# Cross-attention and feed-forward layer on one core: products of the last group in halves, weight transposes of the first group in other units

## The chip, the cores and the metric

The kernel runs on one core of one Trainium2 chip. Its engines are TensorE (matrix products, PE in the profile), VectorE (DVE), ScalarE (ACT), GpSimd (POOL) and SyncE (SP, which issues DMAs); they have queues of their own and meet at semaphores. The metric is the device time of one execution in microseconds (us), smaller is better.

## What is computed

One transformer layer, without its self-attention. `x` and `ctx` are 32 sequences of 64 tokens with 512 features; the features split into 16 heads of 8 by 4 channels (H, dk, M), with a softmax of its own for each channel of a head.

```python
x = x + xattn(layernorm(x), ctx)          # q from x, k and v from ctx
x = x + ffn(layernorm(x))

# xattn
qh, kh, vh = (interfere(proj(t, W, b)) for ...)    # linear layer, then a small mix of channels
scores  = einsum('bhqdm,bhkdm->bhqkm', qh, kh) / sqrt(dk)
weights = softmax(scores, axis=3)
out     = einsum('bhqkm,bhkdm->bhqdm', weights, vh)
return out @ Wo.T + bo

# ffn
out = h @ W.T + b
probs = softmax(h @ gate_w.T + gate_b)             # four ranks 8, 16, 32, 64: take the best
final = (h @ A[:r].T @ B[:, :r].T) of the chosen rank r
return out + final
```

## The kernel before

The tokens are worked off in 8 groups of 4 sequences (256 tokens, two tiles of 128 rows). A group has 8 units, one for each half of a sequence's heads. In `iteration` of the tensor queue a unit is, in this order: the fills of its first slot; `probs_v` (o_ps: the probabilities of the unit before, times the values); the transposition of the maxima (`turn`, L1221); the fills of its second slot; the scores that go into the exponential (`s_exp`, L1234 and L1235); the scores of the next unit for the maxima (`s_max`, L1189); the transposition of the unit's output (`turn_o`, L1179).

VectorE, in the same unit: the reduction of `s_max` to maxima (L966), the low part of the turned output (`turn_lo`, L759), what the first slot's fills need, the shift (L975, L979, two roundings of the negative maximum), the division of o_ps (`out_norm`, L915, L917), then `norms` (statistics and roots of a layer norm), `masks` (copies of the next sequence's keys and queries with channels zeroed, L781 and L787), and at last what the second slot's fills need. ScalarE evacuates fills, applies the norms and does the exponential (L649). GpSimd makes k_top and q_top (`round_qk`, L442, L447) for the maxima of later sequences, the sums `y = x1 + bf` (L501) and the roots of the usual groups.

All other products and transposes are *fills*. They go through two PSUM banks in turn, in the order of their names, and a fill waits until the one two places before it has been drained. Matrices are split in a high and a low part, so that each product is three matmuls for each of four blocks of 128 rows (`three`, L1069). The names: `c0 c1` and `x0 x1` are transposes of the next group's context and normalized rows, `k0` to `k3` and `q0 q1` the projections of the next group, `v0 v1` the values of the own group (needed from units 1 and 5), `o0 o1` the output products of the group before (their sum with x gives x1), `h0 h1` the transposes of x1 after the second norm, `f0 f1` the first columns of the feed-forward product with the gate, `xt0 xt1` the routed low-rank rows, `f2 f3` the other columns. `W..` in group 0 are transposes of Wo and Wf.

Three tables, `SLOTS`, `ZERO_SLOTS` and `LAST_SLOTS`, say which fills stand in which slot of which unit; all queues read them, so they set the order everywhere. The group before is finished in the next one; the last group also begins its own end early (`O0`, `H0` for its first tile), and what is left stands behind the loop (`AFTER`): o1, h1, xt0, xt1 and the second columns in attention banks. The layer norms of the last group run on VectorE alone (`ln_rstd`, L687 to L704): variance, a shift and a subtraction for the first guess of the root, three Newton steps.

## Time and profile before

| | us |
|---|---|
| median of 3 runs | 573.12 |
| lowest, highest run | 570.22, 576.61 |
| profiled execution, its own time | 569.01 |
| its span, first to last instruction | 567.2 |

| engine | busy us | share of the span |
|---|---|---|
| TensorE, matmuls | 513.5 | 91% |
| TensorE, weight loads | 452.1 | 80% |
| VectorE | 394.0 | 69% |
| ScalarE | 195.4 | 34% |
| GpSimd | 194.1 | 34% |

The mean granted clock of TensorE is 0.973 of its 2.4 GHz. The busy shares are means over the whole span; a wait inside one unit is seen only in the waits and in the timeline. Matmuls are pipelined: in a timeline the distance of two starts is what one costs, not its duration.

### The profile page before, as it was taken

The page shows a single profiled execution, that of the slowest core. Times are in us where ns is not written, and L with a number is a line of the kernel's source. Part 1 is how long each engine was busy: PE and PEld are TensorE (multiplying, and loading weights), DVE is VectorE, ACT ScalarE, POOL GpSimd, SP SyncE. Part 2 cuts the span into 40 slices and gives each one's busy share as a digit, 9 for nine tenths or more (in the row PEclk, how much of TensorE's full clock was granted, in tenths as well). Part 3 has the DMA queues.
Part 4 walks back from the last instruction along what each step waited for, and adds up shares of the span by engine and source line. Part 5 has one row for each costly group of instructions (what it writes and reads, how often), then busy time and mean ns, then how long its engine had stood idle before and what let it go on. Part 6 is the DMA issues. An engine that isn't in the chain of part 4 may idle for free.

```text
span 567.2 us, 13877 instructions
## 1 busy us (share of the span) xinstructions
PE 513.5 (91%) x5918; PEld 452.1 (80%) x5918; DVE 394.0 (69%) x957; ACT 195.4 (34%) x380; POOL 194.1 (34%) x296
## 2 busy tenths in 40 slices
PE   3888799799999999999999999999999999868965
PEld 3887688688987898888888898789888888757855
DVE  4677657668776676766866867667676787676645
ACT  1632533234423442244314442344224431241210
POOL 0324620538142543156034804263315612050010
PEclk9988999899999999999999999999999999987997
DMA  6811001002001200110010300120010001000001
GB/s 209 302 39 37 2 22 55 2 2 76 1 1 39 76 1 3 38 40 38 1 39 1 76 2 2 38 75 3 2 38 1 2 1 40 1 1 1 2 37 39
DMA packets 12629, 19.65 MB, mean 35 GB/s; under 512 B 3540, under 2 KB 3540, under 8 KB 12568
## 3 DMA queue, kind: packets, MB, share of 16 engines
q1 hardware_dynamic: 9928, 13.52, 7.3%
q10 hardware_dynamic: 2640, 5.24, 2.6%
q8 instruction: 47, 0.77, 0.6%
q14 instruction: 14, 0.11, 0.1%
HBM read 14.57 MB, written 4.19 MB: 33 GB/s over the span
## 4 chain that ended last, share of the span: by engine, by line
PE 74%; DVE 11%; ACT 7%; DMA 4%; issue 2%; POOL 0%; SPq 0%; DVEq 0%; ACTq 0%; POOLq 0%
PE fill L1069 40%; PE s_exp L1235 11%; PE o_ps L1173 9%; ACT prob L649 4%; PE s_exp L1234 3%; PE turn L1221 2%; DVE actT_lo L759 2%; PE turn L1179 2%; DMA c_in<-in_ctx_dram 2%; DMA v_blk<-in_L_xattn_Wv_dram 2%; PE s_max L1189 2%; DVE cT_lo L759 2%; PE fill L1144 1%; DVE shift L979 1%; PE s_exp L1069 1%
## 5 line engine op out<-in xcount | busy, mean ns | idle before, releaser
L649 ACT ACTIVATE prob<-s_exp 128x1024 f32<-128x1024 f32 x64 | 65.6, 1025 | 157.4 <-PE s_exp L1235 157.2
L442 POOL TENSOR_TENSOR k_top<-qk,chan_mask 128x1024 fp32r<-128x1024 f32 x32 | 67.9, 2122 | 133.1 <-ACT qk L547 122.0
L966 DVE TENSOR_REDUCE top<-s_max 128x16 f32<-128x1024 f32 x64 | 78.1, 1220 | 43.5 <-PE s_max L1189 43.5
L1235 PE MATMUL s_exp<-qk_masked 64*128 64x128 f32 x1024 | 93.4, 301 | 0.0
L1235 PEld LDWEIGHTS s_exp<-qk_masked 64*128 64x128 f32 x1024 | 80.3, 191 | 1.0
L1173 PEld LDWEIGHTS o_ps<-v_blk,prob 128*64 128x64 f32 x2048 | 65.8, 139 | 17.7 <-issue 8.9
L1173 PE MATMUL o_ps<-v_blk,prob 128*64 128x18 f32 x2048 | 72.1, 213 | 4.7 <-ACT prob L649 4.6
L1234 PE MATMUL s_exp<-shift,pick 64*128 64x128 bf16 x512 | 58.9, 220 | 6.1 <-DVE shift L979 6.0
L547 ACT ACTIVATE qk<-fill,bqk 128x256 f32<-128x256 f32 x64 | 28.6, 472 | 84.4 <-PE fill L1069 84.4
L975 DVE TENSOR_SCALAR shift<-turn 128x128 bf16<-128x128 f32 x64 | 18.5, 288 | 48.8 <-PE turn L1221 48.8
L501 POOL TENSOR_TENSOR x_y<-x_y,bf_row 128x512 f32<-128x512 f32 x16 | 20.0, 1277 | 91.6 <-DVE x_y L853 69.0
L560 ACT ACTIVATE v_blk<-fill 64x256 f32<-64x256 f32 x64 | 24.7, 387 | 73.5 <-PE fill L1069 72.9
L461 POOL TENSOR_TENSOR half_vr<-rstd 128x2 f32<-128x2 f32 x39 | 13.9, 356 | 86.1 <-DVE rstd L718 84.1
L1234 PEld LDWEIGHTS s_exp<-shift,pick 64*128 64x128 bf16 x512 | 27.2, 96 | 20.2 <-DVE shift L979 8.2
L1069 PE MATMUL fill<-cT_hi,wT_k_hi 128*128 128x256 f32 x128 | 38.7, 303 | 4.4 <-DVE cT_lo L759 3.7
L781 DVE TENSOR_TENSOR qk_masked<-qk,chan_mask 128x1024 f32<-128x1024 f32 x32 | 41.8, 1306 | 0.0
L1069 PE MATMUL fill<-actT_hi,wT_q_hi 128*128 128x256 f32 x128 | 37.2, 290 | 3.4 <-DVE actT_lo L759 3.4
L979 DVE SCALAR_TENSOR_TENSOR shift<-turn,shift 8x128 bf16<-8x128 f32 x128 | 36.5, 285 | 3.1
L447 POOL TENSOR_TENSOR q_top<-qk,par_mask 128x512 fp32r<-128x512 f32 x32 | 36.9, 1152 | 3.0 <-ACT qk L547 3.0
L1069 PE MATMUL fill<-cT_hi,wT_k_lo 128*128 128x256 f32 x128 | 36.6, 286 | 0.0
L1069 PE MATMUL fill<-cT_lo,wT_k_hi 128*128 128x256 f32 x128 | 36.6, 286 | 0.0
L1069 PE MATMUL fill<-actT_hi,wT_q_lo 128*128 128x256 f32 x128 | 36.0, 282 | 0.0
(192 smaller groups left out, 1245.1 us busy)
## 6 DMA issues: line engine op xcount, KB each, us to landing
x_in<-in_x_dram SPq DMA_DIRECT2D x8, 512.0 KB, 3.7
c_in<-in_ctx_dram SPq DMA_DIRECT2D x8, 512.0 KB, 3.5
out_dram<-x_y SPq DMA_DIRECT2D x7, 512.0 KB, 2.7
qk<-in_L_xattn_Wk_dram ACTq DMA_DIRECT2D x1, 1024.0 KB, 5.0
qk_masked<-in_L_xattn_Wq_dram ACTq DMA_DIRECT2D x1, 1024.0 KB, 6.3
v_blk<-in_L_xattn_Wv_dram ACTq DMA_DIRECT2D x1, 1024.0 KB, 9.7
xbo_pair<-in_L_xattn_Wo_dram ACTq DMA_DIRECT2D x1, 1024.0 KB, 12.0
x_y<-in_L_ffn_W_dram ACTq DMA_DIRECT2D x1, 1024.0 KB, 14.5
```

Of the source, the lines that this page charges most:

```text
L442: nc.gpsimd.tensor_tensor(k_top[b % 2][:], k_sb[par][:, :, toks].unsqueeze(2).broadcast_to([P, KC, M, S]), chan_mask[:].unsqueeze(1).unsqu ...
L447: nc.gpsimd.tensor_tensor(q_top[b % 2][:], q_sb[par][:, :, toks].unsqueeze(2).broadcast_to([P, KC, 2, S]), par_mask[:].unsqueeze(1).unsque ...
L547: last = nc.scalar.activation(dst[:, kb, :], bank[:, kbl * GT:(kbl + 1) * GT], ACT.Identity, bias=bqk[:, w, kb:kb + 1])
L560: last = nc.scalar.activation(dst[:, :, m2 * DK:(m2 + 1) * DK], bank[rows, cols].rearrange("p (n c) -> p n c", c=DK), ACT.Copy)
L649: nc.scalar.activation(prob[:].rearrange("p a b c n -> p (a b c n)"), s_exp[:].rearrange("p a b c n -> p (a b c n)"), ACT.Exp, scale=SCALE)\
L781: nc.vector.tensor_tensor(k_chan[b % 2], k_sb[par][:, :, toks].unsqueeze(2).broadcast_to([P, KC, M, S]), chan_mask[:].unsqueeze(1).unsquee ...
L966: nc.vector.tensor_reduce(top[:, :, 0:2 * M], s_max[:].rearrange("p r k m s -> p r (k m) s"), AX.X, ALU.max)\
L979: last = nc.vector.scalar_tensor_tensor(shift[r0 + 32:r0 + 32 + 2 * M, :], turn[r0:r0 + 2 * M, 0:P], -1.0, shift[r0:r0 + 2 * M, :], ALU.mu ...
L1069: last = mm(dst, a(i_), b(j_), start=(first and n_ == 0), stop=(stop and n_ == 2))
L1173: last = mm(o_ps[a * S:(a + 1) * S, n * VC:(n + 1) * VC], prob[:, r, kbl, mp, a * S:(a + 1) * S], v_blk[:, b, mp, (half * 2 + kbl) * 2 + r ...
L1234: mm(dst, pick[rows, n:n + NE], shift[rows, :], start=True, stop=False)
L1235: last = mm(dst, k_chan[b % 2][rows, kb, 2 * mp:2 * mp + 2].rearrange("p m s -> p (m s)"), q_par[b % 2][rows, kb].rearrange("p a s -> p (a ...
```

## The change

- A product may be issued in pieces (`blocks`): only the first piece waits for the bank, only the last one signals.
- Group 0: the transposes of Wf stand in units 3 (Wf0, Wf1), 6 (Wf2) and 7 (Wf3); k1 to k3 move ahead, and the first half of o0 of group 1 is issued in the second slot of unit 7.
- Last group: v0, o0, o1 and f2 are cut in two, one half in each slot of their unit; v1 is cut over units 3 and 4. h0 and h1 move from the first to the second slot of unit 4, f0 to unit 5's first and f1 to its second, xt0 and xt1 to unit 6, f2 to unit 7. f3 goes behind the loop, o1 of the last group is issued in three pieces around the last turn, and the second columns of tile 0 follow the first ones.
- The statistics of the first tile in the last group are taken a unit earlier; ScalarE applies the norm behind unit 4's first slot.
- The sums `y` of the last two groups wait for the roots of a norm; those of the very last go to another buffer (`c_in`), tile by tile.
- VectorE's first guess of the root is one operation instead of two.

```diff
-NEWTON_STEPS = 3 * NEWTON + 3
+NEWTON_STEPS = 3 * NEWTON + 2
...
-    ZERO_SLOTS = ((("Wo0", "Wo1"), ("Wo2", "Wo3"), ("x0", "x1"), (), ("c0", "c1"), ("Wf0",), ("Wf1",), ("k3",)),
-                  (("v0",), ("v1",), ("q0",), ("q1",), ("k0",), ("k1",), ("k2",), ("Wf2", "Wf3")))
-    LAST_SLOTS = (((), (), (), (), ("h0", "h1"), (), ("O0",), ("f3",)),
-                  (("v0",), ("o0",), ("o1",), ("v1",), ("f0", "f1"), ("xt0", "xt1"), ("f2",), ("H0",)))
+    ZERO_SLOTS = ((("Wo0", "Wo1"), ("Wo2", "Wo3"), ("x0", "x1"), ("Wf0", "Wf1"), ("c0", "c1"), ("k1",), ("k3",), ("Wf3",)),
+                  (("v0",), ("v1",), ("q0",), ("q1",), ("k0",), ("k2",), ("Wf2",), ()))
+    LAST_SLOTS = (((), (), (), (), ("v1",), ("f0",), ("O0",), ()),
+                  (("v0",), ("o0",), ("o1",), (), ("h0", "h1"), ("f1",), ("xt0", "xt1"), ("f2", "H0", "f3")))
+    LAST_PARTS = {(0, 0): ("v0", (0, 1)), (1, 0): ("o0", (0, 1)), (2, 0): ("o1", (0, 1)),
+                  (3, 0): ("v1", (0,)), (3, 1): ("v1", (1, 2)), (7, 0): ("f2", (0, 1))}
+    LAST_REST = {"v0": (2, 3), "o0": (2, 3), "o1": (2, 3), "v1": (3,), "f2": (2, 3)}
...
+            def y_sums(it):
+
+                g = it.g
+                for name in ("o0", "o1"):
+                    pool.wait_ge(bank_drained[it.bank(name)], it.drained(name))
+                pool.wait_ge(y_stored, g * 16)
+                for j in range(TT):
+                    last = nc.gpsimd.tensor_tensor(y[:, j, :], x1[:, j, :], bf_row[:], ALU.add)
+                last.then_inc(y_begun, 1)
...
+                if it is AFTER:
+
+                    for j, root in enumerate((rstd_done[1], normed[1])):
+                        pool.wait_ge(root, NG if j == 0 else NG * TT)
+                        nc.gpsimd.tensor_tensor(y_last[:, j, :], x1[:, j, :], bf_row[:], ALU.add).then_inc(y_begun, 1)
+                elif it.post and it.prep:
+                    y_sums(it)
...
                         round_qk(b, it.parity)
+                        if b == 2 and it is FINAL:
+                            pool.wait_ge(rstd_done[1], g)
+                            y_sums(it)
...
+                    elif u == 4 and it is FINAL:
+                        act.wait_ge(fill_done, it.first)
+                        ln_apply(1, g - 1, x1, hn)
...
-                nc.vector.tensor_scalar(t.bitcast(I32), v.bitcast(I32), 1, None, ALU.logical_shift_right).then_inc(step, 1)
+                nc.vector.tensor_scalar(r.bitcast(I32), v.bitcast(I32), -0.5, RSQRT_GUESS, ALU.mult, ALU.add).then_inc(step, 1)
                 dve.wait_ge(step, count + 2)
-                nc.vector.tensor_scalar(r.bitcast(I32), t.bitcast(I32), -1.0, RSQRT_GUESS, ALU.mult, ALU.add).then_inc(step, 1)
-                dve.wait_ge(step, count + 3)
...
-                    if u == 3:
-                        x1_made(it, "o0", "o1")
-                        layer_norm(1, g - 1, x1)
+                    if u == 2:
+                        x1_made(it, "o0")
+                        nc.vector.bn_stats(st[:, 1, 0, :], x1[:, 0, :]).then_inc(stats_done[1], 1)
+                    elif u == 3:
+                        x1_made(it, "o1")
+                        ln_stats(1, g - 1, x1, BOTH, (1,))
+                        ln_rstd(1, g - 1)
...
-            def do_fill(it, name):
+            def do_fill(it, name, blocks=range(KC)):
...
-                pe.wait_ge(bank_drained[b], it.free(name))
+                if blocks[0] == 0:
+                    pe.wait_ge(bank_drained[b], it.free(name))
...
-                    pe.wait_ge(oT_done, (g if name[0] == "O" else g - 1) * UG + (j + 1) * UG // 2)
-                    for c in range(KC):
+                    late = 1 if blocks[-1] < KC // 2 else 0
+                    pe.wait_ge(oT_done, (g if name[0] == "O" else g - 1) * UG + (j + 1) * UG // 2 - late)
+                    for c in blocks:
...
-                last.then_inc(fill_done, 1)
+                if blocks[-1] == KC - 1:
+                    last.then_inc(fill_done, 1)
...
+            def pieces(it, s, u):
+
+                if it is ZERO and (u, s) == (UG - 1, 1):
+                    do_fill(usual(1, 1), "o0", (0, 1))
+                if it is not FINAL:
+                    for name in it.slots[s][u]:
+                        begun = (2, 3) if (it.g, name) == (1, "o0") else range(KC)
+                        do_fill(it, name, begun)
+                    return
+                if (u, s) in LAST_PARTS:
+                    do_fill(it, *LAST_PARTS[u, s])
+                for name in it.slots[s][u]:
+                    if name != "f3":
+                        do_fill(it, name, LAST_REST.get(name, range(KC)))
...
+            do_fill(FINAL, "f3")
+            probs_v(NG * UG, 1, BG - 1)
+            do_fill(AFTER, "o1", (0,))
+            turn_o(NG * UG)
+            do_fill(AFTER, "o1", (1,))
+            do_fill(AFTER, "o1", (2, 3))
             pe.wait_ge(bank_drained[FINAL.bank("H0")], FINAL.drained("H0"))
+            out_first(0, attention_bank(0), True).then_inc(ag_done, 1)
             out_second(0, half_bank(1), True, True)
-            probs_v(NG * UG, 1, BG - 1)
-            pe.wait_ge(oT_done, NG * UG - 1)
-            turn_o(NG * UG)
-            do_fill(AFTER, "o1")
-            out_first(0, attention_bank(0), True).then_inc(ag_done, 1)
```

## Rows read from the trace of the kernel before

**Rows 1.** The page, its first line: span and number of instructions.

```profile
span 567.2 us, 13877 instructions
```

**Rows 2.** Timeline around 104 us: start us, us, engine, line, operation [idle before, releaser].

```profile
103.08 1.84 DVE L781 TENSOR_TENSOR qk_masked<-qk,chan_mask 128x1024 f32<-128x1024 f32 x1
103.80 2.87 POOL L442 TENSOR_TENSOR k_top<-qk,chan_mask 128x1024 fp32r<-128x1024 f32 x1
104.32 0.33 PE L1179 MATMUL turn<-ident,o_sb 128*128 128x128 f32 x1
...
104.84 2.38 DVE L787 TENSOR_TENSOR qk_masked<-qk,par_mask 128x512 f32<-128x512 f32 x1
...
107.88 0.80 PE L1069 MATMUL fill<-wT_o_hi,oT_hi 128*128 128x512 f32 x1 [3.22 <-DVE wT_f_lo L759]
...
112.30 1.11 PE L1173 MATMUL o_ps<-v_blk,prob 128*64 128x18 f32 x32
```

**Rows 3.** VectorE's operations on qk_masked, whole span: min/median/max ns, first and last start.

```profile
L781 DVE TENSOR_TENSOR qk_masked<-qk,chan_mask x32: 1215/1216/1836, 45.1 to 513.7; 128x1024 f32<-128x1024 f32 x32
L787 DVE TENSOR_TENSOR qk_masked<-qk,par_mask x32: 681/684/2378, 47.5 to 514.9; 128x512 f32<-128x512 f32 x32
```

**Rows 4.** Timeline of GpSimd in the last group.

```profile
496.65 2.50 POOL L501 TENSOR_TENSOR x_y<-x_y,bf_row 128x512 f32<-128x512 f32 x2 [24.05 <-DVE x_y L853]
...
501.95 1.89 POOL L442 TENSOR_TENSOR k_top<-qk,chan_mask 128x1024 fp32r<-128x1024 f32 x1
```

**Rows 5.** Chain that ended last, 470 to 567.2 us: start us, us, what.

```profile
492.61 2.79 PE fill L1069 x12
...
512.26 5.86 PE fill L1069 x24
```

**Rows 6.** Waits of TensorE, 470 to 567.2 us: total us, times, longest us.

```profile
PE fill L1144 <- ACT xn L569: 4.0, 1, 4.0
...
PE o_ps L1173 <- ACT prob L649: 3.5, 5, 0.9
...
PE fill L1069 <- DVE oT_lo L759: 0.8, 1, 0.8
PE turn L1179 <- DVE o_sb L917: 0.8, 1, 0.8
```

**Rows 7.** Timeline of TensorE in the last group and behind it.

```profile
477.54 1.11 PE L1173 MATMUL o_ps<-v_blk,prob 128*64 128x18 f32 x32 [0.63 <-ACT prob L649]
...
497.98 1.11 PE L1173 MATMUL o_ps<-v_blk,prob 128*64 128x18 f32 x32 [0.63 <-ACT prob L649]
...
523.68 0.24 PE L1234 MATMUL s_exp<-shift,pick 64*128 64x128 bf16 x2 [0.77 <-DVE shift L979]
...
539.75 0.24 PE L1234 MATMUL s_exp<-shift,pick 64*128 64x128 bf16 x2 [0.57 <-DVE shift L979]
...
554.53 0.87 PE L1144 MATMUL fill<-ident,xn 128*128 128x128 f32 x4 [3.87 <-DVE xn L702]
```

**Rows 8.** Timeline of VectorE in the last group and behind it.

```profile
497.12 1.23 DVE L966 TENSOR_REDUCE top<-s_max 128x16 f32<-128x1024 f32 x1 [0.61 <-PE s_max L1189]
498.26 0.28 DVE L759 TENSOR_TENSOR oT_lo<-turn,oT_hi 128x128 fp32r<-128x128 f32 x1
...
500.83 1.28 DVE L673 BATCH_NORM_STATS2 st<-x_y 128x6 f32<-128x512 f32 x2
...
502.56 1.31 DVE L687 TENSOR_SCALAR var<-mv 128x2 f32<-128x2 f32 x1
...
532.81 0.68 DVE L673 BATCH_NORM_STATS2 st<-x_y 128x6 f32<-128x512 f32 x1
...
536.19 0.16 DVE L704 SCALAR_TENSOR_TENSOR minus_mr<-mv,rstd 128x1 f32<-128x1 f32 x1
...
551.30 0.96 DVE L694 TENSOR_TENSOR half_vr<-rstd 128x1 f32<-128x1 f32 x1
```

**Rows 9.** Stretch 507 to 508 us: busy us of each engine, TensorE's granted clock, DMA.

```profile
507.00:508.00 1.00, 0.00 (x0) 0.00 (x0) 1.00 (x2) 0.87 (x2) 0.00 (x0) 0.50 0.00 0
```

More of the change, by code:

```diff
@@ L149, in usual @@
         return Iteration(g, parity, True, True, first_fill(g), SLOTS)
-    def post_tile(it, kind, j):
-        return (FINAL, kind.upper() + "0") if it is AFTER and j == 0 else (it, f"{kind}{j}")
     def run_groups(iteration):
@@ L493, in iteration @@
                     ln_roots(0, g + 1)
-                if it.post:
-                    for j in range(TT):
-                        made, name = post_tile(it, "o", j)
-                        pool.wait_ge(bank_drained[made.bank(name)], made.drained(name))
-                    pool.wait_ge(y_stored, g * 16)
-                    for j in range(TT):
-                        last = nc.gpsimd.tensor_tensor(y[:, j, :], x1[:, j, :], bf_row[:], ALU.add)
-                    last.then_inc(y_begun, 1)
+                if it is AFTER:
[4 more added lines that the diff above has]
+                    y_sums(it)
                 if it.prep:
@@ L634, in iteration @@
                 for u in range(UG):
-                    if u == 4 and it.post:
-                        act.wait_ge(fill_done, it.done("x1") if it.prep else it.first)
+                    if u == 4 and it.post and it.prep:
+                        act.wait_ge(fill_done, it.done("x1"))
                         ln_apply(1, g - 1, x1, hn)
-                    elif u == 7 and it is FINAL:
+                    if u == 7 and it is FINAL:
                         act.wait_ge(fill_done, it.done("h1"))
@@ L1078, in out_first, with out_second @@
                 return last
-            def out_second(tile, dst, first, stop):
+            def out_second(tile, dst, first, stop, blocks=range(KC)):
                 tok = slice(tile * P, (tile + 1) * P)
-                for c in range(KC):
+                for c in blocks:
                     last = three_onto(dst, lambda i_: actT[i_][:, c, tok], lambda j_: wT["f"][j_][:, c, FN:FN + DM // 2], c,
@@ L1133, in do_fill @@
                 elif name[0] == "v":
-                    for c in range(KC):
+                    for c in blocks:
                         last = three(bank, lambda i_: cT[i_][:, c, tok], lambda j_: wT["v"][j_][:, c, :], c)
                 elif name[0] in "oO":
-                    pe.wait_ge(oT_done, (g if name[0] == "O" else g - 1) * UG + (j + 1) * UG // 2)
-                    for c in range(KC):
+                    late = 1 if blocks[-1] < KC // 2 else 0
+                    pe.wait_ge(oT_done, (g if name[0] == "O" else g - 1) * UG + (j + 1) * UG // 2 - late)
+                    for c in blocks:
                         last = three(bank, lambda i_: oT[i_][:, c // 2, c % 2, tok], lambda j_: wT["o"][j_][:, c, :], c)
@@ L1153, in do_fill @@
                     needs(f"xt{j - TT}")
-                    out_lora(j - TT, bank, slice(0, DM), True, False)
-                    last = out_second(j - TT, bank[:, DM // 2:DM], False, True)
-                last.then_inc(fill_done, 1)
+                    if blocks[0] == 0:
+                        out_lora(j - TT, bank, slice(0, DM), True, False)
+                    last = out_second(j - TT, bank[:, DM // 2:DM], False, True, blocks)
+                if blocks[-1] == KC - 1:
+                    last.then_inc(fill_done, 1)
             for name in BEFORE.names:
@@ L1197, in iteration @@
                     b, half = u // 2, u % 2
-                    for name in it.slots[0][u]:
-                        do_fill(it, name)
+                    pieces(it, 0, u)
                     first = isinstance(g, int) and g == 0 and u == 0
@@ L1221, in iteration @@
                     tr(turn[:, 0:P], top[:].rearrange("p r n -> p (r n)"), ident[:]).then_inc(max_turned, 1)
-                    for name in it.slots[1][u]:
-                        do_fill(it, name)
+                    pieces(it, 1, u)
                     pe.wait_ge(shift_done, g * UG + (u + 1))
```

17 lines of the change are left out of this document (9 added, 8 removed).

## The prediction

> **What bounds the kernel now.** The page gives 567.2 us from the first to the last instruction [rows 1]. In the six middle groups TensorE hardly stops, and the change leaves their code alone, so I looked for TensorE's idle time in the first group and in the last: the waits of TensorE over each stretch first, then the timeline around the longest ones.
>
> At the end of group 0 TensorE issues the last transposition of unit 7 at 104.32 us and starts the first output product of group 1, o0, only at 107.88 [rows 2]. It waits there for the fill bank of Wf2. VectorE has to drain that bank, but stands in its masks from 103.08 to past 107: two operations whose medians are 1.22 and 0.68 us [rows 2, 3]. GpSimd builds k_top in the same stretch, 2.87 us long against 1.89 alone [rows 2, 4]. The rows show an order: each mask runs its own length once the GpSimd operation in front of it has ended, and the GpSimd operation behind is late by that much. Behind the idle time the twelve matmuls of o0 take 4.4 us up to the next o_ps, against 2.79 for such a dozen in the last group [rows 2, 5].
>
> In the last group the waits of TensorE name 4.0 us for the normalized rows before h0, 3.5 us in five waits for the softmax numerators, and two of 0.8 us around the last turn [rows 6]; 3.87 us more stand before h1 [rows 7]. The wait for the numerators comes in every unit: 0.63 us, and the 0.33 us of the transposition before it, ahead of o_ps [rows 2, 7]. The 4.0 us end a chain on VectorE that starts at 500.83. Its first small operation takes 1.31 us, up to the end of GpSimd's k_top at 503.84 [rows 4, 8]; the chain for one tile, with GpSimd still, takes 532.81 to 536.35, 3.5 us [rows 8]. At 507 us the granted clock is at 0.50, the 1.2 GHz level [rows 9], and f0 and f1 then take 5.86 us [rows 5]. By the factor of o0, 4.4 to 2.79, they would take 3.7 at the full clock.
>
> **The change, part by part.** T is the transposition of the maxima in unit 3 of the last group: before, o_ps at 497.98 and 1.1 us, so 499.1 [rows 7].
>
> *First group, term A.* The transposes of Wf move to units 3, 6 and 7, and k1 to k3 come earlier. Unit 7 now holds Wf3 ahead of its o_ps and half of o0 behind it (1.4 us, half of 2.79). GpSimd's k_top and q_top for group 1 wait for the last k product only, drained some 5 us earlier now, so that both rounds end before VectorE's masks begin. What goes: the wait, 3.5 us; the slow clock in o0, 4.4 - 2.8 = 1.6, of which I take 1.5; and the 1.4 us of the half that is already done. What comes: units 3 to 7 grow, since two transposes or a k product fill the gap before o_ps and run over it, and unit 6 has so little behind its transposition that it waits for the shift. I take 0.5 us for all that, nearer to nothing than to the whole half in full view, 1.4: the gap of 0.96 us is there in each of these units too. A = -(3.5 + 1.5 + 1.4 - 0.5) = -5.9, between -5.0 and -6.4. If the half had no cover, Wf2 still being drained late, the wait of 3.5 would be back.
>
> *Last group up to T, term B.* Each product is cut: half ahead of o_ps, in the 0.96 us gap, half behind the transposition. From unit 0 to unit 3 it took 497.98 - 477.54 = 20.44 us, 6.8 a unit; with the gap filled a unit takes about 5.9. Unit 0 puts 1.45 us ahead of o_ps where 0.9 was idle, so it starts 0.56 later; units 0 and 1 then take 5.9 and 5.85. Unit 2 is longer, since VectorE is late in it. From transposition to transposition it does shift and division (1.73, from T to 500.83), the statistics of one tile (0.64, moved here), two masks (1.22, 0.68), the sum of o1 (as wide as the second mask, 0.68), the reduction (1.23) and the low part (0.28) [rows 3, 8]: 6.46, less 0.3 for operations that start before the one ahead has ended (498.26 against 497.12 + 1.23), plus 0.1 to TensorE, 6.25. From 0 to 3: 0.56 + 5.9 + 5.85 + 6.25 = 18.56, B = 18.56 - 20.44 = -1.9. Were VectorE no limit it would be -2.3; were each half as exposed as the gap that it fills, 0.
>
> *From T to the exponents of unit 5, term C.* Before: 523.68 - 499.1 = 24.6 [rows 7]. Now the statistics begin at T + 1.7, one tile is left, GpSimd is still (its y sums now wait for the roots) and one step of 0.2 is gone: 3.5 - 0.2, end T + 5.1. Reduction and low part of unit 4 follow, to T + 6.5; TensorE transposes the maxima, and h0 and h1 behind them; VectorE does shift and division to T + 8.4, then the masks, and only then the low parts of h0 and h1, since these stand in the second slot now. Here the moved y sums cost: they start at T + 5.2 and take 2.5, and GpSimd's k_top behind them takes 1.89, T + 7.8 to T + 9.7 [rows 4], across the start of the masks. In the order seen at 104 us [rows 2], mask one runs from T + 9.7 to 10.85, q_top to 11.85, mask two to 12.4, and h0's low part (0.65) ends at T + 13.05; f0 starts at T + 13.1. With the masks at their medians [rows 3] it would be T + 11. The Trainium skill, "SBUF — State Buffer", section "Who interferes with whom", says that a VectorE operation with two SBUF inputs and a GpSimd operation that reads SBUF exclude each other, and the loser blocks fully: by that rule f0 starts at T + 13.1, by the medians alone at T + 11, and the masks at 104 us agree with the rule [rows 2].
>
> TensorE has had little to do since T + 4.2, as between 503.8 and 507 before, so I take the low clock for f0 (half of 5.86, 2.9), for the o_ps behind it (1.1 by 1.58, 1.7) and for part of f1 (2.4, between 1.9 and 2.9). Exponents of unit 5: 13.1 + 2.9 + 1.7 + 0.1 + 2.4 + 0.2 = T + 20.4, C = 20.4 - 24.6 = -4.2. Without the low clock T + 18.1; without it and the lock T + 16.1, C = -8.5.
>
> *Exponents of unit 5 to those of unit 7, term D.* Before: 539.75 - 523.68 = 16.07 [rows 7]. Now: exponents, maxima and turn 1.85; O0 2.8, under which f1's sum and the routing run on VectorE; o_ps 1.1; transposition, xt0, xt1 and the wait for the shift 1.4: unit 6 at +7.15. Then VectorE's division 0.5, the norm of O0 3.35 (3.54 less a step), reduction and low part 1.4, transposition and shift 1.35, with f2 hidden on both sides of o_ps: +6.6. Sum 13.75, D = -2.3. If the norm hid f2 less, up to 1 us of it would be lost. f3 leaves this stretch.
>
> *Exponents of unit 7 to the end, term E.* f3 stands before the last o_ps where the second product of tile 0 stood: +0.4. The two waits of 0.8 with their latencies, 1.9 together, get two blocks of o1 as cover; 0.4 remain: -1.5. In the norm of the last tile one step goes, 0.2, and one of 0.96 shrinks to 0.16 (536.19 against 551.30, where GpSimd's y sums ran [rows 8]), since those now wait until the rows are normalized: -1.0. E = -2.1. Behind h1 nothing changes, 567.2 - 554.53 = 12.7, with the low clock there as now; with the clock kept up it is 1.8 less. The last rows are stored from another buffer by as many transfers as before. The step saved in group 0's norm lies beside k products: nothing.
>
> **Sum.** 5.9 + 1.9 + 4.2 + 2.3 + 2.1 = 16.4. The profiled execution took 569.0 (1.8 around its span): it would take 552.6. It is the fastest of the four known ones; the timed runs go from 570.2 to 576.6 around a median of 573.1. By that median: 573.1 - 16.4 = 556.7.
>
> **Rivals.** *The lock and the clock don't bite.* If GpSimd's k_top is through before the masks and the clock stays up in unit 4 and at the end, C is -8.5 and E -3.9: sum 22.5, 550.6 us. For it: gaps of 0.96 us in every unit leave the clock up. Against it: the masks come only 0.6 us behind the start of k_top.
>
> *VectorE becomes the bound.* The halves only move TensorE's gaps; B and D give nothing, E 1.0 less: 5.9 + 4.2 + 1.1 = 11.2, 561.9 us. For it: unit 2 is already at VectorE's 6.25. Against it: odd units have no masks, 1.8 us of room.
>
> *The first group doesn't do it.* Half of o0 waits for Wf2 as all of o0 does now: 3.5 and the slow clock's 1.5 come back, gain 11.4, 561.7 us. Against it: Wf2 now stands ahead of VectorE's masks.
>
> *Slower.* The low clock, once fallen, stays to the end because thin stretches never raise it. A microsecond of TensorE work at full clock costs 0.58 more at the low one (4.4 to 2.79). From 28 us of such work the gain of 16.4 is gone. From unit 4 on about 32 follow (an estimate: four units' scores and o_ps at 2.5, five dozens of matmuls of o and f at 2.8 or 1.9 and six smaller ones at 1.4), of which some 5 are counted as slow already: no change. From unit 0 on four units of 5.9 come before that, 56 in all, so 51 more: 30 lost, 587 us. Against it: the clock was back within two products after 508.
>
> **How the numbers follow.** Forecast 0.50 (553 to 560 by the spread of the runs), no lock or clock 0.27, VectorE 0.15, first group 0.04, slower 0.04, half of that near no change. The range reaches from a little below the better rival, 549, to above the two weaker ones, 565. A change under 1% (567.4 to 578.8) can't be told from none. Faster 0.94, same 0.04, slower 0.02.
>
> **What would show it.** A: o_ps of group 1 about 1.6 us behind unit 7's last transposition instead of 8.0, o0 in two pieces, clock 1.00. B: no wait for prob in units 0 to 3. C: the masks of unit 4 longer than their medians beside k_top, f0 about 13 us behind T, clock 0.50 in f0. D: a wait of about 1 us for the shift or the maxima in units 6 and 7. E: a wait before h1 of under 2 us. The forecast is wrong if those masks keep their medians, if the clock holds, or if odd units too wait for VectorE.

## The result and the profile after

The changed kernel takes 553.84 us (median; 552.86 to 557.28), the kernel before 572.69 us beside it (570.22 to 576.61). The ratio is 0.9675 with an interval of 0.9606 to 0.9744: about 19 us less. The forecast was 556.7 us in a range of 549 to 565. The profiled execution after took 553.76 us, of which the span is 551.9.

The page after, its first line, against [rows 1]:

```profile
span 551.9 us, 13874 instructions
```

The end of the first group, timeline of TensorE after, against [rows 2] (start us, us, engine, line, operation, [idle before, releaser]):

```profile
104.15 0.33 PE L1258 MATMUL turn<-ident,top 128*128 128x128 f32 x1
104.23 0.48 PE L1088 MATMUL fill<-wT_o_hi,oT_hi 128*128 128x512 f32 x1
...
107.47 0.33 PE L1202 MATMUL turn<-ident,o_sb 128*128 128x128 f32 x1
107.56 0.48 PE L1088 MATMUL fill<-wT_o_hi,oT_hi 128*128 128x512 f32 x1
...
109.14 1.11 PE L1196 MATMUL o_ps<-v_blk,prob 128*64 128x18 f32 x32
```

o0 comes in two pieces, at 104.23 and 107.56, and o_ps of group 1 follows the last transposition by 1.67 us; before it was 112.30 - 104.32 = 7.98 [rows 2].

The waits of TensorE from 464 us on, after, against [rows 6] (total us, times, longest us; one of the two waits for the shift, at 464.71, is still in the group before the last):

```profile
PE turn L1258 <- DVE oT_lo L774: 3.3, 3, 1.3
PE s_exp L1270 <- DVE shift L998: 1.6, 2, 0.8
PE fill L1165 <- DVE xn L717: 1.5, 1, 1.5
...
PE fill L1088 <- DVE actT_lo L774: 1.2, 1, 1.2
```

The 4.0 us for the normalized rows, the 3.5 us for the numerators and the two waits of 0.8 us around the last turn are gone. What is left waits for VectorE, save 0.4 us. The timeline of TensorE after, against [rows 7]:

```profile
475.06 1.11 PE L1196 MATMUL o_ps<-v_blk,prob 128*64 128x18 f32 x32
...
494.45 0.30 PE L1258 MATMUL turn<-ident,top 128*128 128x128 f32 x1 [0.88 <-DVE oT_lo L774]
...
507.39 0.39 PE L1088 MATMUL fill<-wT_f_hi,actT_hi 128*128 128x324 f32 x1 [1.16 <-DVE actT_lo L774]
...
512.40 0.24 PE L1270 MATMUL s_exp<-shift,pick 64*128 64x128 bf16 x2
...
519.51 0.24 PE L1270 MATMUL s_exp<-shift,pick 64*128 64x128 bf16 x2 [0.78 <-DVE shift L998]
...
524.83 0.30 PE L1258 MATMUL turn<-ident,top 128*128 128x128 f32 x1 [1.07 <-DVE oT_lo L774]
...
539.00 0.63 PE L1165 MATMUL fill<-ident,xn 128*128 128x128 f32 x4 [1.47 <-DVE xn L717]
```

No o_ps of units 0 to 3 waits any more. T is at 494.45, f0 at 507.39, the exponents of unit 5 at 512.40, h1 at 539.00; the exponents of unit 7 start at 526.21. VectorE and GpSimd in unit 4, after, against [rows 3, 4]:

```profile
499.53 0.16 DVE L719 SCALAR_TENSOR_TENSOR minus_mr<-mv,rstd 128x2 f32<-128x2 f32 x1
499.77 2.49 POOL L496 TENSOR_TENSOR x_y<-x_y,bf_row 128x512 f32<-128x512 f32 x2 [17.30 <-DVE minus_mr L719]
...
502.22 1.89 POOL L445 TENSOR_TENSOR k_top<-qk,chan_mask 128x1024 fp32r<-128x1024 f32 x1
...
502.95 2.25 DVE L796 TENSOR_TENSOR qk_masked<-qk,chan_mask 128x1024 f32<-128x1024 f32 x1
...
504.07 2.02 POOL L450 TENSOR_TENSOR q_top<-qk,par_mask 128x512 fp32r<-128x512 f32 x1
...
505.12 1.52 DVE L802 TENSOR_TENSOR qk_masked<-qk,par_mask 128x512 f32<-128x512 f32 x1
```

The norm of the rows, at 499.53, ends 5.2 us behind T; then the y sums push k_top and q_top onto the masks, which take 2.25 and 1.52 us. And the granted clock around f0, after, against [rows 9] (each row: a stretch, its length, busy us of TensorE, of its weight loads, VectorE, ScalarE and GpSimd, the clock, DMA):

```profile
502.00:504.00 2.00, 1.92 (x17) 1.57 (x18) 1.92 (x5) 1.20 (x2) 2.00 (x2) 0.61 0.00 0
504.00:506.00 2.00, 2.00 (x21) 1.68 (x15) 2.00 (x2) 0.41 (x1) 2.00 (x2) 0.54 0.00 0
506.00:508.00 2.00, 0.84 (x5) 0.68 (x6) 2.00 (x4) 0.79 (x2) 0.09 (x1) 1.00 0.00 0
```

The low clock fell before f0, into the scores of unit 4, and was gone when f0 began.

**Where the time went.** I cut the span at five points that every profile has: x0 of group 0 (the transposes of the first normalized rows), o_ps of group 1, T, the exponents of unit 5 (S5) and of unit 7 (S7). The lengths, in us, with the two later profiles of the changed kernel beside the first:

| stretch | term | forecast | before | after | difference | after, 2nd | after, 3rd |
|---|---|---|---|---|---|---|---|
| start to x0 | none | 0 | 67.11 | 69.42 | +2.3 | 69.91 | 70.24 |
| x0 to o_ps of group 1 | A | -5.9 | 45.19 | 39.72 | -5.5 | 39.73 | 42.06 |
| o_ps of group 1 to T | B | -1.9 | 386.72 | 385.31 | -1.4 | 385.31 | 385.34 |
| T to S5 | C | -4.2 | 24.66 | 17.95 | -6.7 | 17.96 | 19.47 |
| S5 to S7 | D | -2.3 | 16.07 | 13.81 | -2.3 | 13.80 | 13.80 |
| S7 to the end | E | -2.1 | 27.45 | 25.69 | -1.8 | 25.79 | 25.79 |
| sum | | -16.4 | 567.2 | 551.9 | -15.3 | 552.5 | 556.7 |

The five terms come to -17.6. The 42.06 in the third profile holds a clock of 0.50 from 71 to 77 us. The span shows only -15.3, because the start of this pair of profiles went against the change by 2.3 us. The code up to x0 is the same in both kernels, but for one operation less in a norm. So that is taken up first.

### The profile page after: what moved, and what is told of

It is laid out like the page before. It is cut to its first block, busy times and chain, and to the rows that moved or that the text cites. A ratio compares the mean times of both kernels' runs of the same rounds, so it can differ in the third digit from the quotient of the medians.

```text
span 551.9 us, 13874 instructions
## 1 busy us (share of the span) xinstructions
PE 509.5 (92%) x5918; PEld 447.0 (81%) x5918; DVE 390.8 (71%) x953; ACT 196.1 (36%) x380; POOL 193.9 (35%) x296
## 4 chain that ended last, share of the span: by engine, by line
PE 76%; DVE 11%; ACT 5%; DMA 4%; issue 2%; SPq 0%; POOL 0%; DVEq 0%; ACTq 0%; POOLq 0%
PE fill L1088 41%; PE s_exp L1271 12%; PE o_ps L1196 9%; PE s_exp L1270 4%; ACT prob L666 3%; PE turn L1258 2%; PE turn L1202 2%; DVE actT_lo L774 2%; PE s_max L1212 2%; DMA c_in<-in_ctx_dram 2%; DVE cT_lo L774 2%; DMA v_blk<-in_L_xattn_Wv_dram 2%; DVE shift L998 1%; PE fill L1165 1%; PE s_exp L1088 1%
## 5 line engine op out<-in xcount | busy, mean ns | idle before, releaser
L1088 PE MATMUL fill<-actT_lo,wT_q_hi 128*128 128x256 f32 x128 | 36.0, 281 | 0.0
```

The costliest lines, as they stand in the source:

```text
L1088: last = mm(dst, a(i_), b(j_), start=(first and n_ == 0), stop=(stop and n_ == 2))
```

## The experiments

**The changed kernel again, two profiles and times.** No edit.

> The changed kernel itself, for a second trace beside the runs of the kernel before. Theory (the clock falls at places that the change does not touch): the matmuls from 26 to 76 us do the same work in both kernels up to the transposes of Wf, so the 2.3 us by which the first trace of the changed kernel was late at 69 us (69.42 against 67.11 before) belong to the clock, not to the change; in this trace the low clock stands elsewhere and x0 of group 0 starts anywhere from 67 to 70 us. Rival (the change itself delays the start): x0 starts again within 0.2 us of 69.4. Time 551 to 557 us.

> The changed kernel once more, beside the two others on the same chip. Theory: the code up to the fills of group 0's unit 0 is that of the kernel before, so the start takes 67 to 70 us by where the low clock falls in it, whatever the kernel; from the o_ps of unit 0 of the last group to the end it takes 77.0 us within 0.7, as in the two profiles of it. Rival (the later start belongs to the change): x0 of group 0 again at 69.4 us or later.

Measured: 555.51 us (552.04 to 558.74), ratio 0.9695, interval 0.9647 to 0.9743; then 553.07 us (551.51 to 558.53), ratio 0.9659, interval 0.9606 to 0.9713. x0 stands at 69.91 and 70.24, so "69.4 or later" came true, though "within 0.2 us of 69.4" did not. Over the fourteen profiles of these kernels x0 lies between 67.04 and 72.01, and what it goes with is the low clock. Summed over slices of 1 us from 14 us on, the clock was at its lower level for some 7 us before x0 in three profiles (x0 at 67.04 to 69.19), for 10 in seven (68.61 to 70.08), for 14 in three (69.91 to 71.60) and for 17 in one (72.01). The two profiles that have the start of the kernel before lie among the others: its own at 67.11, beside 67.04 in the run with the y sums behind GpSimd's round, whose start is that of the changed kernel and whose low clock fell in the same places; the one with the first group's part alone at 69.00, in the second lot. So these profiles show no delay by the change itself; one well under 1 us could not be told. The granted clock of the start, from 27 to 31 us, kernel before (columns as above):

```profile
27.00:31.00 4.00, 4.00 (x38) 4.00 (x36) 3.07 (x8) 1.86 (x4) 0.00 (x0) 1.00 0.50 132
```

The same stretch of the changed kernel:

```profile
27.00:31.00 4.00, 4.00 (x25) 4.00 (x25) 3.49 (x11) 0.89 (x4) 0.00 (x0) 0.62 0.36 131
```

In the one the clock is full here and stays so to 35 us (it is low later, from 36 to 39 and from 50 to 53 us); in the other it is at its lower level for most of 27 to 35 us, upon dense work, and again from 62 to 65 us. The start of the profile before is the second earliest of the fourteen, so its span is a lucky one to compare with; the median before lies 4 us above that execution. In the third profile it is 78.45 us from unit 0's o_ps to the end, not the 77.0 within 0.7 that I expected; the next rows show why.

The 3rd profile of the changed kernel also shows what the forecast had taken for the rule: the low clock inside f0. Timeline of TensorE there:

```profile
510.59 0.49 PE L1088 MATMUL fill<-wT_f_hi,actT_hi 128*128 128x324 f32 x1 [2.75 <-DVE actT_lo L774]
...
513.98 1.17 PE L1196 MATMUL o_ps<-v_blk,prob 128*64 128x18 f32 x32
...
517.11 0.24 PE L1270 MATMUL s_exp<-shift,pick 64*128 64x128 bf16 x2
```

Its stretches by clock:

```profile
506.00:508.00 2.00, 1.84 (x29) 1.50 (x27) 2.00 (x2) 1.14 (x2) 2.00 (x2) 1.00 0.00 0
508.00:510.00 2.00, 0.00 (x0) 0.00 (x0) 2.00 (x3) 0.59 (x2) 1.30 (x1) 1.00 0.00 0
510.00:512.00 2.00, 1.41 (x6) 1.44 (x7) 2.00 (x3) 0.00 (x0) 0.00 (x0) 0.68 0.00 0
```

Here the scores of unit 4 ran at the full clock, so TensorE stood 2.75 us before f0 instead of 1.16, and f0 started at the same place (510.59 - 497.64 = T + 12.95). Then the clock fell in f0: 3.39 us from f0 to o_ps instead of 1.93. T to S5 is 19.47 us. In the five other profiles with the code from T to S5 unchanged it is 17.95 to 17.98.

**The first group's part alone.** The kernel before, with the new table of group 0 and o0 of group 1 in two pieces.

```diff
-    ZERO_SLOTS = (... ("Wf0",), ("Wf1",), ("k3",)), ... ("k2",), ("Wf2", "Wf3")))
+    ZERO_SLOTS = (... ("k1",), ("k3",), ("Wf3",)), ... ("Wf2",), ()))
...
+                    if it is ZERO and u == UG - 1:
+                        do_fill(usual(1, 1), "o0", (0, 1))
```

> The kernel before, with the first group's part alone (other units for the transposes of Wf, half of o0 in unit 7). My theory: the part is worth 5.5 us (8.0 us from the last turn of group 0 to the next o_ps become 1.7, units 3 to 7 grow by 0.8), so about 567 us against 572.7. Rival (the 3.2 us by which o_ps came earlier in the trace are all that it is worth): 569.5. In the trace o_ps of group 1 stands 42.2 us behind the start of x0 in group 0 (67.11 to 112.30 is 45.2 before; 69.42 to 109.14 is 39.7 in the changed kernel): 39.7 by the first, 42 by the rival.

Measured: 566.77 us, ratio 0.9875 (0.9833 to 0.9918), some 7 us less than before by the medians, where I had put 5.5. Timeline of TensorE:

```profile
69.00 1.33 PE L1123 MATMUL fill<-ident,xn 128*128 128x128 f32 x8 [1.73 <-ACT xn L569]
...
108.72 1.11 PE L1176 MATMUL o_ps<-v_blk,prob 128*64 128x18 f32 x32
```

From x0 to o_ps 39.72 us, exactly as in the changed kernel, against 45.19 before. Term A stands on its own.

**The last group's part alone.** The changed kernel with the table of group 0 of before, o0 of group 1 whole.

```diff
-    ZERO_SLOTS = (... ("k1",), ("k3",), ("Wf3",)), ... ("Wf2",), ()))
+    ZERO_SLOTS = (... ("Wf0",), ("Wf1",), ("k3",)), ... ("k2",), ("Wf2", "Wf3")))
...
-                if it is ZERO and (u, s) == (UG - 1, 1):
-                    do_fill(usual(1, 1), "o0", (0, 1))
```

> The changed kernel with the first group as before: the last group's part alone. By the terms that the two traces show (up to T 1.4, T to the exponents of unit 5 6.6, to those of unit 7 2.3, to the end 1.9) it is worth 12.2 us, about 560.5 us, and with the first group's part of 5.5 the two make up the whole. Rival (the two overlap, or the last group's gain depends on what the clock does): under 9 us, over 563.5 us.

Measured: 560.51 us, ratio 0.9775 (0.9737 to 0.9813), 13 us less than before. T to S5 is 17.97 us, S5 to S7 13.80. The two parts give 7 and 13 us, together 20; the whole gave 18.3 beside them (573.79 to 555.51). Within the intervals they add up; these medians give no sign that one part takes anything from the other.

**Whole products in units 0 to 3.** The changed kernel with v0, o0 and o1 in one piece behind the transposition, and three blocks of v1 there.

```diff
-    LAST_PARTS = {(0, 0): ("v0", (0, 1)), (1, 0): ("o0", (0, 1)), (2, 0): ("o1", (0, 1)),
-                  (3, 0): ("v1", (0,)), (3, 1): ("v1", (1, 2)), (7, 0): ("f2", (0, 1))}
+    LAST_PARTS = {(3, 1): ("v1", (0, 1, 2)), (7, 0): ("f2", (0, 1))}
```

> The changed kernel with v0, o0 and o1 of the last group whole, in the second slot as before, and v1 in three blocks behind and one in the next unit; all else as changed. My theory (the halves fill the 0.96 us gap in front of o_ps, and VectorE limits unit 2): the gaps come back, three units from o_ps to o_ps take 20.3 us instead of 19.2, and the time is 1 to 1.5 us over that of the changed kernel. Rival (VectorE is the bound of these units, the halves move nothing): within 0.3 us of it. In the trace: waits for prob in units 0 to 3 of 0.6 to 0.9 us each by the first, none by the second.

Measured: 557.70 us, ratio 0.9728 (0.9686 to 0.9770), 2.2 us above the changed kernel of the same chip. Its waits of TensorE:

```profile
PE o_ps L1195 <- ACT prob L665: 2.8, 4, 0.9
```

Its timeline:

```profile
476.34 1.11 PE L1195 MATMUL o_ps<-v_blk,prob 128*64 128x18 f32 x32 [0.63 <-ACT prob L665]
...
496.78 1.11 PE L1195 MATMUL o_ps<-v_blk,prob 128*64 128x18 f32 x32 [0.63 <-ACT prob L665]
```

The waits for the numerators are back, and from unit 0 to unit 3 it is 20.44 us, the 20.44 of before to the hundredth. The halves are what shortens these units: from transposition to transposition the changed kernel takes 494.45 - 476.10 = 18.35, 2.1 us less, where I had put 1.1. The difference of the two medians is not clear of their intervals.

**The y sums at their old place.** The changed kernel, the sums of the last-but-one group released by o1 alone and ahead of GpSimd's last two rounds.

```diff
-                elif it.post and it.prep:
+                elif it.post:
                     y_sums(it)
...
-                        if b == 2 and it is FINAL:
-                            pool.wait_ge(rstd_done[1], g)
-                            y_sums(it)
```

> The changed kernel with the y sums of the last-but-one group where they stood before, ahead of the last two rounds of GpSimd and waiting for the sum of o1 only. Theory: they start when o1 is drained, one unit and a half before T + 5, so k_top runs from about T + 1.1 to T + 3.0 and q_top to T + 3.9. The masks of unit 4 are free (1.22 and 0.68), but the small operations of the norm, T + 3.1 to T + 5.1 now, stand behind q_top and end about 1 us later: f0 at T + 12.0 to 12.7 instead of 12.9, the time 0.2 to 0.9 us under that of the changed kernel. Rival (moving the sums was what frees the norm's chain, as in the kernel before, where its first small operation took 1.31 us): the norm ends 2 us later or more, f0 at T + 14, the time 1 us or more over.

Measured: 556.11 us, ratio 0.9715 (0.9667 to 0.9762). VectorE and GpSimd in unit 3:

```profile
500.98 1.04 POOL L450 TENSOR_TENSOR q_top<-qk,par_mask 128x512 fp32r<-128x512 f32 x1
501.12 0.92 DVE L703 TENSOR_SCALAR rstd<-var 128x2 int32<-128x2 int32 x1
501.97 1.89 POOL L445 TENSOR_TENSOR k_top<-qk,chan_mask 128x1024 fp32r<-128x1024 f32 x1
502.07 1.81 DVE L706 TENSOR_TENSOR half_vr<-rstd 128x2 f32<-128x2 f32 x1
...
503.92 0.96 DVE L708 SCALAR_TENSOR_TENSOR half_vr<-half_vr,var 128x2 f32<-128x2 f32 x1
```

The rival holds. Both rounds now run beside the norm, and three of its operations, 0.16 us each when alone, last until the GpSimd operation beside them ends. The norm ends at T + 8.4 instead of 5.2, TensorE's transposition in unit 4 waits 3.35 us, and T to S5 is 20.73 us instead of 17.95. The masks are free (1.22 and 0.68), and it helps nothing. I had put only one round beside the norm; I hadn't seen that the round before it is held up by the sums too. By the medians it lies 0.6 to 3 us above the changed kernel, which these intervals don't separate; the 2.8 us are those of the stretch.

**The y sums behind the last round.**

```diff
-                        if b == 2 and it is FINAL:
+                        if b == 3 and it is FINAL:
                             pool.wait_ge(rstd_done[1], g)
                             y_sums(it)
```

> The changed kernel with the moved y sums of the last-but-one group put behind GpSimd's last round of k_top and q_top instead of ahead of it. Theory (these sums push the round under the masks of unit 4, and that makes the masks 2.25 and 1.52 us instead of 1.22 and 0.68): the round runs two units earlier, right behind the maxima's scores, the masks are back at 1.22 and 0.68, VectorE has h0's low part 1.9 us earlier. TensorE then waits no more before f0, where it waits 1.2 us now; its own scores, at the low clock, end only 0.0 to 0.3 us before, so f0 starts 11.0 to 11.7 us behind T instead of 12.9, and the time is 1.2 to 1.9 us under that of the changed kernel. Rival (the lock costs nothing, since TensorE's slow scores would hold f0 anyway or the y sums meet other work of VectorE): f0 stays at T + 12.5 or more, the time within 0.5 us of the changed kernel.

Measured: 553.68 us, ratio 0.9676 (0.9627 to 0.9725), the same as the changed kernel. The round now starts as soon as the scores allow, upon the masks of unit 2:

```profile
489.28 1.90 POOL L445 TENSOR_TENSOR k_top<-qk,chan_mask 128x1024 fp32r<-128x1024 f32 x1 [9.17 <-PE s_max L1212]
489.33 2.40 DVE L802 TENSOR_TENSOR qk_masked<-qk,par_mask 128x512 f32<-128x512 f32 x1
491.13 1.49 POOL L450 TENSOR_TENSOR q_top<-qk,par_mask 128x512 fp32r<-128x512 f32 x1
...
493.80 0.45 PE L1258 MATMUL turn<-ident,top 128*128 128x128 f32 x1 [2.59 <-DVE oT_lo L774]
```

The masks of unit 4 are back at 1.21 and 0.68 us. But unit 2 takes 8.0 us instead of 6.3, and f0, now without a wait, starts at T + 12.5 behind scores at the low clock; from the transposition of unit 0 to S5 it is 37.94 us against 36.30 in the changed kernel. The collision was moved, not removed, and the rival's price (nothing gained) was the right one.

**The round held until the masks of unit 2 are made, sums behind it.** The edit above, and

```diff
                     for b in (2, 3):
                         pool.wait_ge(scores_done, g * UG + 2 * (b - 1))
+                        if b == 3 and it is FINAL:
+                            pool.wait_ge(masked, g * BG + 3)
                         round_qk(b, it.parity)
```

> The changed kernel with the moved y sums behind GpSimd's last round, and that round held until VectorE's masks of unit 2 are made (in the run with the y sums behind the round alone, the round fell upon those masks: the second one took 2.40 us and T came 1.7 us late). Theory: the round runs from T - 2 to T + 1, beside nothing of VectorE with two inputs from memory, so unit 2 is back at 6.3 us; the masks of unit 4 keep 1.22 and 0.68; TensorE waits no more before f0, which starts 11.7 us behind T (12.9 now, of which 1.2 are TensorE's wait): 1.2 us less than the changed kernel. Rival (TensorE's own scores at the low clock fill the gap, as in the run before, where f0 stood without a wait at T + 12.5): 0.4 us or less.

Measured: 552.75 us, ratio 0.9641 (0.9595 to 0.9686). Timeline:

```profile
494.31 1.89 POOL L445 TENSOR_TENSOR k_top<-qk,chan_mask 128x1024 fp32r<-128x1024 f32 x1 [10.04 <-DVE qk_masked L804]
...
504.75 1.22 DVE L798 TENSOR_TENSOR qk_masked<-qk,chan_mask 128x1024 f32<-128x1024 f32 x1
...
507.32 0.39 PE L1090 MATMUL fill<-wT_f_hi,actT_hi 128*128 128x324 f32 x1 [0.87 <-DVE actT_lo L776]
```

Unit 2 is 6.3 us again, the masks of unit 4 have their medians, f0 starts at T + 11.1, and T to S5 is 16.11 us: 1.84 less than 17.95. In this profile the clock did not fall in unit 4 at all, which is why f0 could come before T + 11.7 and still wait 0.87 us. The third profile of the changed kernel has these scores at the full clock too, and f0 at T + 12.95 there: at the same clock the free masks brought f0 1.87 us forward.

**The masks of unit 4 in unit 5.** GpSimd as in the changed kernel.

```diff
-                odd = b == BG - 1 or b == 1 and it.post and it.prep
+                odd = b == BG - 1 or b == 1 and it.post and it.prep or b == 2 and it is FINAL
```

> The changed kernel with the masks of unit 4 made in unit 5 instead, behind its division; GpSimd as in the changed kernel. Theory: VectorE goes from the division of unit 4 straight to the low parts of h0 and h1, so f0 waits for TensorE's own scores only and starts at T + 11.7; GpSimd's round ends before unit 5, so its masks take 1.22 and 0.68 and lie beside f1 and the scores of unit 5, where VectorE has room: 1.2 us less than the changed kernel, and the exponents of unit 6 do not wait for the masks. Rival (VectorE is the bound in unit 5 once it also does the masks, 1.9 us): f0 earlier, but unit 6 starts as late as now, nothing gained.

Measured: 552.13 us (549.04 to 553.29), ratio 0.9616 (0.9563 to 0.9668). Timeline of VectorE, then of TensorE, in unit 4:

```profile
502.73 1.43 DVE L774 TENSOR_TENSOR actT_lo<-fill,actT_hi 128x512 fp32r<-128x512 f32 x2
```

```profile
505.77 0.40 PE L1088 MATMUL fill<-wT_f_hi,actT_hi 128*128 128x324 f32 x1
```

The low parts follow the division at once, f0 stands behind TensorE's own work without a wait (T + 11.55), T to S5 is 16.60 us, and S5 to S7 keeps its 13.80: VectorE has the room in unit 5, where the masks take 1.22 and 0.68 us.

**Both moves together.** The edits of the last two.

> Both moves together: GpSimd's last round held until the masks of unit 2 are made and ahead of the y sums, and the masks of unit 4 made in unit 5. Each alone took the stretch from T to the exponents of unit 5 from 17.95 us to 16.1 (round) and 16.6 (masks). Theory (what is left is TensorE's own work: f0 had no wait in the run with the masks moved, and 0.87 us in the run with the round moved): 15.2 to 16.1 us for the stretch, the time 1.9 to 2.7 us under the changed kernel. Rival (the first half of the low part of h0 and h1 or ScalarE's norm is next, so that the two gains are the same gain): 16.1 us or more, no faster than the better of the two.

Measured: 551.55 us (551.06 to 552.21), ratio 0.9623 (0.9577 to 0.9670). T to S5 is 16.60 us, no less than with either alone, as the rival had it. f0 has no wait and starts at T + 11.56, but the clock of this profile is 0.50 from 502 to 504 us, and that of the other with 16.11 us was not low. Whether the two gains are one can't be read from profiles at different clocks; it stays open. These three versions have the lowest medians measured, 551.55 to 552.75 against 553.07 to 555.51 of the changed kernel; all stand clear of the kernel before. That they beat the changed kernel is shown in the stretch (1.35 to 1.84 us), not by the intervals of the whole.

**o1 of the last group in one piece.**

```diff
-            do_fill(AFTER, "o1", (0,))
+            pe.wait_ge(oT_done, NG * UG - 1)
             turn_o(NG * UG)
-            do_fill(AFTER, "o1", (1,))
-            do_fill(AFTER, "o1", (2, 3))
+            do_fill(AFTER, "o1")
```

> The changed kernel with o1 of the last group in one piece behind the last transposition, as before the change; f3 stays ahead of the last o_ps and the first columns stay ahead of the second. Theory (its pieces cover the waits around that transposition): TensorE waits about 0.7 us for the divided output and 0.7 us for the low part of its transposition, o1 ends 1.2 to 1.4 us later, and with it h1 and the end: 1.2 to 1.4 us over the changed kernel. Rival (the order does nothing, as the second columns of tile 0 lie between o1 and h1 and take up the delay): the wait before h1 stays at 1.5 us and the time within 0.4 us.

Measured: 557.97 us, ratio 0.9740 (0.9698 to 0.9782), 2.5 to 5 us above the medians of the changed kernel. Timeline of TensorE:

```profile
534.27 0.30 PE L1202 MATMUL turn<-ident,o_sb 128*128 128x128 f32 x1 [0.78 <-DVE o_sb L932]
535.36 0.48 PE L1088 MATMUL fill<-wT_o_hi,oT_hi 128*128 128x512 f32 x1 [0.78 <-DVE oT_lo L774]
...
536.29 0.63 PE L1088 MATMUL fill<-wT_o_hi,oT_hi 128*128 128x512 f32 x1
...
544.61 0.63 PE L1165 MATMUL fill<-ident,xn 128*128 128x128 f32 x4 [1.47 <-DVE xn L717]
```

Both waits of 0.78 us are back, and the clock falls behind them (0.50 from 536 to 539 us): the twelve matmuls take 535.36 to 539.79, 4.43 us instead of 2.79. S7 to h1 is 15.82 us against 12.80. So the pieces are worth 3.0 us here, 1.4 as waits covered and 1.6 as a clock that stays up. I had expected the first alone. In the profile before, o1 stood behind the same two waits and kept the full clock; with the first group's part alone, where the tail is that of before, it did not, and S7 to h1 was 16.30 us instead of 14.78. In all eleven profiles with the pieces it is 12.78 to 12.81.

**The last y sums released by the sums o0 and o1.**

```diff
-                    for j, root in enumerate((rstd_done[1], normed[1])):
-                        pool.wait_ge(root, NG if j == 0 else NG * TT)
+                    for j, (made, name) in enumerate(((FINAL, "O0"), (AFTER, "o1"))):
+                        pool.wait_ge(bank_drained[made.bank(name)], made.drained(name))
```

> The changed kernel with the last y sums released by the sums o0 and o1 alone, as before, and no longer by the roots of the norm. Theory: GpSimd's sum of tile 1 then runs beside the small operations of the last norm, one of which grows from 0.16 to about 0.96 us, as in the kernel before; h1 and the end come 0.8 us later. Rival (the wait for the roots is no gain, since the small operations lie under TensorE's columns of tile 0): the wait before h1 stays at 1.5 us, the time within 0.2 us.

Measured: 555.92 us, ratio 0.9706 (0.9651 to 0.9761), the same as the changed kernel. S7 to h1 is 12.81 us. VectorE and GpSimd:

```profile
534.46 1.28 POOL L511 TENSOR_TENSOR c_in<-x_y,bf_row 128x512 f32<-128x512 f32 x1 [15.88 <-DVE x_y L868]
...
535.50 0.15 DVE L704 TENSOR_SCALAR var<-mv 128x1 f32<-128x1 f32 x1
```

No operation of the norm grows. Only one tile is left to sum at that point, 1.28 us, and it is over at 535.74, before the products of two inputs begin (535.88). In the kernel before, both tiles were summed there in one go. The wait for the roots adds nothing to that. By these times the splitting by tile did it; no run has both tiles summed at once in the new order, so that is argued.

## Why the prediction was right, and where its steps missed

**The whole.** By the sum 16.4 us were to go; the five stretches gave 17.6 and the medians 18.9. The stretches missed the sum by -2.5 in C and by +0.4, +0.5 and +0.3 in A, B and E, so part of the closeness is errors that cancel. The 1.3 us between the stretches and the medians lie outside this pair of profiles. In the only other profile with the last group of before, that of the first group's part alone, it took 23.85 us from T to S5, 17.42 from S5 to S7 and 29.21 from there to the end, 70.5 together; in the profile before it was 68.2. So that profile, on which the sum was made, was an early one in its last group too. That this makes up the 1.3 us is argued from two profiles, not shown. The median of 553.84 lies 2.9 us under the forecast and 3.2 over the better rival's 550.6, so the number alone does not choose between them; the stretches do.

**A** (-5.9 forecast, -5.5 measured). All steps were seen: o0 in two pieces, o_ps 1.67 us behind the transposition (1.6 forecast), clock 1.00, the masks without GpSimd beside them. Mis-sized was "I take 0.5 us for all that": units 3 to 7 of group 0 grew by 0.84 us. Two transposes ahead of the o_ps of unit 3 cost 0.17 us, but a k product in place of one transpose cost 0.62 and 0.73 in the units behind; the stretch up to the o_ps of unit 7 gave 1.06 back.

**B** (-1.9, -1.4). The mechanism holds, as the run with whole products shows. The units took 6.02, 6.04 and 6.29 us where 5.9, 5.85 and 6.25 had been set, so VectorE's bound in unit 2 was worked out to 0.04 us, and the filling of the gap was priced a little low, in unit 0's later start too (0.67 instead of 0.56).

**C** (-4.2, -6.7). Up to f0 every time came out: the norm ended at T + 5.2 (5.1), the masks took 2.25 and 1.52 us in the order seen at 104 us, f0 started at T + 12.9 (13.1). Each mask ran nearly its own length (1.09 and 0.55 us, against medians of 1.22 and 0.68) once the GpSimd operation ahead had ended: k_top ends at 504.11, mask one at 505.20, q_top at 506.09, mask two at 506.64. The Trainium skill, "SBUF — State Buffer", section "Who interferes with whom", has it that the loser blocks fully; by that rule f0 was to start at T + 13.1, by the medians alone at T + 11, and the trace agrees with the rule, also where the lock was taken away (T + 11.1).

The step that failed is "so I take the low clock for f0, for the o_ps behind it and for part of f1". The low clock did come after TensorE's thin stretch, idle from 499.8 to 501.2 us, but it came upon the scores of unit 4, where it cost nothing, since TensorE had to wait 1.16 us for VectorE anyway. By f0 it was over (the prediction's own sign, a clock of 0.50 in f0, did not show), and S5 came at T + 17.95, the 18.1 that the text gave for a full clock: 5.0 us behind f0 where 7.3 had been put. In one of six profiles it did hit f0; there S5 came at T + 19.5, still under the forecast's 20.4, since o_ps and f1 stayed at the full clock.

**D** (-2.3, -2.3). The exponents of unit 6 came 7.11 us behind S5 (7.15 forecast) and those of unit 7 another 6.70 (6.6), with the waits of 0.78 us for the shift and 1.07 us for the turned output in units 6 and 7. What the sum does not name is why so much was there to gain. The clock of the profile before is low at this place, behind three waits of 0.49 to 0.77 us ahead of and at S5 (columns as above):

```profile
524.00:526.00 2.00, 2.00 (x24) 1.90 (x23) 0.24 (x1) 0.00 (x0) 0.00 (x0) 0.52 0.00 0
```

From S5 to the o_ps of unit 6 it took 6.28 us there and 4.74 after, at a clock of 1.00. So some 1.5 of the 2.3 us are the clock; with the first group's part alone, where the last group is that of before, it is low from 519 to 526 us and S5 to S7 takes 17.42.

**E** (-2.1, -1.8). S7 to h1 went from 14.78 to 12.79, -2.0, with a wait of 1.47 us before h1; from h1 to the end it took 12.9 instead of 12.7, with a clock of 0.50 from 540 to 546 us (before, from 555 to 561). Two reasons were off, though. The pieces of o1 also keep the clock up, which was no gain against this profile of before, but is one against others. And the operation of 0.96 us shrank, by the run with the sums released early, because the last sums are made tile by tile, not "since those now wait until the rows are normalized".

**The rivals.** The better one (no lock, no clock) was half right: the lock bit, the clock for the most part didn't. VectorE as the bound did not take back B and D: units 0 and 1 wait for nothing, and its waits stand behind unit 2 (0.88 us), in unit 4 and at f0, and in units 6 and 7 as forecast. The first group did its part. The low clock never stayed.

## What to carry to other kernels

When a small stretch of work is cut in two to fill a gap, price the gap from the timeline, and then ask whether the gap also lets the clock fall: the last product in pieces saved 1.4 us of waits, and 1.6 us of clock against an execution in which the clock fell behind those waits. When an operation of GpSimd is moved off one operation of VectorE, follow what is queued behind it; here the same round of k_top and q_top cost time beside the norm, beside the masks of unit 4 and beside those of unit 2, and was free only in a place picked for it. And compare profiles stretch by stretch between points that both have, before believing a difference of spans.

## What was not expected of the hardware

The granted clock falls at other places in the same code from one execution to the next. The start up to x0 took 67.04 to 72.01 us in fourteen profiles; T to S5 took 17.95 to 17.98 or 19.47; from h1 to the end it was 10.95 and 10.98 us in the two profiles that kept the full clock to the end, and 12.99 in one that lost it for 7 us. So two executions of the same code differ by more than several terms of this sum. The Trainium skill, "TensorE: Matmul & The Clock Gate", section "Part 1: The HAM clock gate (the "warmup" mystery)", says that the number of slow matmuls at a kernel's start varies from run to run. The traces agree: the second sixteen of the first matrix products, the same code in all fourteen, take 1.95 to 3.21 us. They show such a variation in the last group as well.

An operation of VectorE on two numbers per partition can last 1.81 us beside GpSimd (0.16 alone). The two take turns, so a chain of such operations loses once for every GpSimd operation that is queued: three operations took 3.69 us in place of 0.5.
